# Router rows of the token ranks by chunk, and picks and digits in other waits, in an eleven-stage kernel on one core

## The chip, the cores and the metric

The kernel runs on one core of one Trainium2 chip. The metric is the time on the device in microseconds (us). The profiler records one execution; its engines are called PE (TensorE matmul), PEld (TensorE weight load), DVE (VectorE), ACT (ScalarE), POOL (GpSimd) and SP (SyncE).

## The reference, cut to what matters

Two sequences (B = 2) of 1024 image and 128 text tokens of width 64 pass through four layers, each a token mixer and a feed-forward part with residuals. The change lies around the second feed-forward (`L0_ffn`), which sends only the tokens with the largest router weight through its MLP, and touches work for the last graph layer (`L2_ffn`), which selects edges.

```python
def _L0_ffn_ref(x, attention_mask, wr, br, w1, b1, w2, b2):
    weights = (jnp.einsum('bsd,do->bso', x, wr) + br)[..., 0]
    k = max(1, int(CAPACITY * s)); kk = k - 1 if k > 1 else 1
    _, idx = jax.lax.top_k(weights, k)
    sel_idx = idx[:, :kk]
    ...
    h = jax.nn.gelu(jnp.einsum('bkd,dh->bkh', sel, w1) + b1)
    y = jnp.einsum('bkh,hd->bkd', h, w2) + b2
    y = y * w_sel[..., None]
    ...
    return processed + x

h = h + _L0_ffn_ref(_layernorm(h, axis=-1), ...)
h = h + _L1_attn_ref(_layernorm(h, axis=-1), ...)   # a linear scan over the tokens
h = h + _L1_ffn_ref(_layernorm(h, axis=-1), ...)    # argmax router, 32 experts
h = h + _L2_attn_ref(_layernorm(h, axis=-1), ...)   # a complex linear scan
h = h + _L2_ffn_ref(_layernorm(h, axis=-1), ..., L2_ffn_edge_index)  # edges among 262144
```

## The kernel before, in words

Everything stays in SBUF. Tokens lie in nine blocks of 128 (KB = 9), in three chunks of 384 tokens (NCH = 3); both batches lie side by side, so a transposed chunk (`XF`) holds batch 0 in partitions 0 to 63 and batch 1 in 64 to 127. The slices `own[0]` and `own[1]` are these halves. The program is one hand-written instruction stream per engine, ordered by semaphores; there is no planner. What stands next in an engine's stream is what runs next on it.

The stages around the change, in order:

- **Layernorm 3** (DVE, ACT). PE turns X by chunk (`turn`, L1538), ACT copies each turned chunk to `XF` (L467).
- **Router rows** (L1698 to L1704). For each batch PE multiplies the router weights `wr`, repeated in all columns, with the batch's half of `XF`, one product of 384 columns per chunk, two passes each. The result goes to six PSUM banks (`WBANK`: 3, 4, 5 for batch 0, then 6, 7, 0). All six products stand behind one wait for the three XF copies, batch 0 first; after a batch's third product `wrow_ready` rises. ACT copies the six tiles to `WROW` (the tensor `SA`), batch by batch (L577).
- **Columns** (L1707). After all six copies PE transposes 18 one-row pieces into one PSUM bank, raises `wcol_ready`, and DVE copies them (L1132) as `WC`, which raises `wcol_used`.
- **Ranks** (L1147 to L1152). DVE compares each row with each of its tokens' weights and counts, for seven of nine blocks; ACT does blocks 1 and 7 after it has done its part of the MLP (L589 to L592). PE starts the MLP's products (L1560) on `wcol_used`. At L1157 DVE takes in ACT's counts.
- **The first scan** (L1177 to L1180). After layernorm 4, PE and ACT produce the forces (L1751, L612) in `SA`; DVE scans them in 22 update steps of three operations. Then PE multiplies the states (L1744, `y_ready`), DVE adds a bias (L1214), ACT takes GELU and sigmoid (L617, L620), and layernorm 5 follows (from L1220). Its router (PE, L1735) is awaited by DVE at L1228.

Work for the graph layer is put into DVE's waits. `pick_last(n)` does the next n of 96 picks on the flagged edges: a MAX8 takes the eight largest of a segment of 128 (L882), a MATCH_REPLACE8 strikes them out (L880); picks 0 to 15, 32 to 47 and 64 to 79 are MAX8, the others MATCH_REPLACE8. Each raises `picked_out`; from pick 16 on, a pick waits for the one 16 before it. Before the change 20 picks lie in the first stage, 26 behind the scan powers, 34 behind layernorm 3, 16 behind layernorm 4. `edge_digits()` (L893 to L900) turns the picked keys to digits in seven operations and stands behind the first scan. POOL waits for all 96 picks and then adds `e_last` to `e_key` over 2048 columns (L427, in the tensor `gam`), which raises `keys_ready`; DVE and ACT wait for that before they start on the expert layer's edges and hidden tiles, at about 251 us. Next in POOL's stream is the residual of layernorm 6.

Of the kernel before, what the change touches and what calls it, by code (L numbers as in the profile page):

```python
# [9 lines left out]
B, D = 2, 64  # L10
# [5 lines left out]
CH = 384  # L16
NCH = N // CH
BC = CH // P
# [26 lines left out]
SEG, SEG_TOP = 128, 24  # L45
SEGS = EC // SEG
# [45 lines left out]
def build(nc, xT, txt, gammaT, edges, weights, out):  # L92
    ctx = ExitStack()
    with ctx:
        def sb(name, shape, dt=F32):
            return ctx.enter_context(nc.sbuf_tensor(name, shape, dt))

        def sem(name):
            return ctx.enter_context(nc.semaphore(name))


        ps = ctx.enter_context(nc.psum_tensor("ps", [P, 8, 512], F32))
# [7 lines left out]
        XF = sb("XF", [P, N])  # L110
# [31 lines left out]
        def w(name, rows=slice(0, P)):  # L142
            at, width = COLS[name]
            return W_all[rows, at:at + width]
# [6 lines left out]
        own = (slice(0, D), slice(D, P))  # L151
# [16 lines left out]
        WBANK = ((3, 4, 5), (6, 7, 0))  # L168


        def flat(t):
            return t[:, :, :, :].rearrange("p k b d -> p (k b) d")
# [15 lines left out]
        turned, xf_ready = sem("turned"), sem("xf_ready")  # L188
# [114 lines left out]
        def turn_chunks(u):  # L303
# [19 lines left out]
        wrow_ready, wrow_copied, wcol_ready, wcol_used, ranks_ready = (sem(n) for n in (  # L323
            "wrow_ready", "wrow_copied", "wcol_ready", "wcol_used", "ranks_ready"))
# [133 lines left out]
        def _(act):  # L458
            step = Chain(act, act_step)

            def input_to_channels(t, scale=None, bias=None):

                for c in range(NCH):
                    act.wait_ge(turned, NCH * t + c + 1)
                    dst, src = XF[:, c * CH:(c + 1) * CH], ps[:, c, 0:CH]
                    if scale is None:
                        nc.scalar.activation(dst, src, ACT.Copy).then_inc(xf_ready, 1)  # L467
                    else:
                        nc.scalar.activation(dst, src, ACT.Identity, bias=bias, scale=scale).then_inc(xf_ready, 1)
# [101 lines left out]
            squares()  # L571
            root(then=ACT.Gelu_apprx_tanh)
            input_to_channels(2)
            for b in range(B):
                act.wait_ge(wrow_ready, b + 1)
                for c in range(NCH):
                    nc.scalar.activation(WROW[:, b, c * CH:(c + 1) * CH], ps[:, WBANK[b][c], 0:CH], ACT.Identity,  # L577
                                         bias=w("br"), scale=1.0).then_inc(wrow_copied, 1)
            mlp(1, 2, ACT.Gelu_apprx_tanh, w("f_b1"))
# [123 lines left out]
            for n in range(AHEAD + 1, NCH * E2):  # L703
                c = (n - AHEAD) // E2
# [58 lines left out]
        def _(dve):  # L763
# [19 lines left out]
            def statistics(src, arrive=None):  # L783

                for c in range(NCH):
                    q = slice(2 * BC * c, 2 * BC * (c + 1))
                    if arrive:
                        arrive(c)
                    link(V.reduce_sum(st[:, 0, q], src[:, q], AX.X))  # L789
                    V.scalar_tensor_tensor(flat(XC)[:, q], bc(st[:, 0, q], D), -1.0 / D, src[:, q],  # L790
                                           ALU.mult, ALU.add).then_inc(centred_ready, 1)
                    if c:
                        square_sum(c - 1)
                square_sum(NCH - 1)
                norms[0] += 1
# [16 lines left out]
            def layernorm(src, dst, n, arrive=None):  # L812

                statistics(src, arrive)
                inverse_root(st[:, 3, :])
                scaled(dst, flat(XC), n, D)
# [21 lines left out]
            def out_psum():  # L838
                return ps[:, 0:NCH, 0:CH]
# [29 lines left out]
            picks = [0]  # L869

            def pick_last(n):

                for i in range(picks[0], picks[0] + n):
                    j, replace, k = i // (2 * SEGS), i // SEGS % 2, i % SEGS
                    segment = e_last[:, k * SEG:(k + 1) * SEG]
                    top = cand[:, k * SEG_TOP + 8 * j:k * SEG_TOP + 8 * j + 8]
                    if i >= SEGS:
                        dve.wait_ge(picked_out, i + 1 - SEGS)
                    if replace:
                        V.match_replace(segment, top, segment, 0.0).then_inc(picked_out, 1)  # L880
                    else:
                        V.max(top, segment).then_inc(picked_out, 1)  # L882
                picks[0] += n
# [7 lines left out]
            def edge_digits():  # L891

                link(V.tensor_scalar(cand_i, cand, -1.0, None, ALU.add))  # L893
                link(V.tensor_scalar(cand_j, cand_i, 12, NLO - 1, ALU.logical_shift_right, ALU.bitwise_and))
                link(V.tensor_scalar(cand_i, cand_i, 18, None, ALU.arith_shift_right))
                link(V.tensor_copy(digit_hi, cand_i))
                link(V.tensor_copy(digit_lo, cand_j))
                dve.wait_ge(weights_in[4], 16)
                link(V.tensor_copy(ident_b[:, :], w("ident")))
                link(V.tensor_copy(digit_values[:, :, :], bc(w("iota128")[:, 0:NLO], 2)))  # L900
# [118 lines left out]
            for b in range(B):  # L1019
                rows = slice(b * D, (b + 1) * D)  # L1020
# [47 lines left out]
            for b in range(B):  # L1068
                rows = slice(b * D, (b + 1) * D)
# [56 lines left out]
            dve.wait_ge(weights_in[2], 16)  # L1126
            dve.wait_ge(residual_ready, 2)
            layernorm(flat(H), flat(X), 3, arrive=after_mlp(0))
            pick_last(34)
            dve.wait_ge(wcol_ready, 1)  # L1130
            WC = st[:, 5, :]
            V.tensor_copy(WC, ps[:, 1, 0:Q]).then_inc(wcol_used, 1)  # L1132
# [70 lines left out]


            layernorm(flat(H), flat(X), 4)
            pick_last(16)
            assert picks[0] == 2 * SEGS * (SEG_TOP // 8)
            dve.wait_ge(force_ready, 2 * NCH)
            scan(0)
            edge_digits()  # L1210
            out3 = out_psum().rearrange("p c (q d) -> p c q d", d=D)
            for c in range(NCH):
                dve.wait_ge(y_ready, c + 1)
# [8 lines left out]


            layernorm(flat(H), flat(X), 5, arrive=after_silu)
            dve.wait_ge(router_ready, 1)
            lv = LG[:, :, :].rearrange("p k (b e) -> p (k b) e", b=B)
            for c in range(NCH):
# [145 lines left out]
            own, far, top = node_w[:, 1, 0, :, :], node_w[:, 1, 1, :, :], node_w[:, 2, 0, :, :]  # L1373
# [10 lines left out]
            own, far = node_w[:, 0, 0, :, :], node_w[:, 0, 1, :, :]  # L1384
# [144 lines left out]
        def _(pe):  # L1529
            MM = nc.tensor.matmul  # L1530
# [69 lines left out]
            for i, name in enumerate(("tok_Wq", "tok_Wk")):  # L1600
                for th in range(2):
                    last = MM(ps[:, 2 * i + th, :], w(name), XF[:, th * 512:(th + 1) * 512], start=True, stop=True)
            last.then_inc(tok_proj, 1)
            for k in range(IB):
                last = MM(ps[:, 4 + k // 4, (k % 4) * P:(k % 4 + 1) * P], XF[:, k * P:(k + 1) * P], w("tok_Wv"), start=True, stop=True)
# [23 lines left out]
            for i in range(2):  # L1629
                pe.wait_ge(kept_copied, i + 1)  # L1630
                for k in range(4 * i, 4 * i + 4):
                    last = MM(ps[:, i, (k % 4) * P:(k % 4 + 1) * P], T2_flat[:, k * P:(k + 1) * P], w("tok_Wo"), start=True, stop=True)
# [13 lines left out]
            for t in range(2):  # L1646
                last = MM(bank[:, 128 + t * D:128 + (t + 1) * D], w("WvT"), w("Wo")[:, t * D:(t + 1) * D], start=True, stop=True)
# [4 lines left out]
            for c in range(NCH):  # L1652
                last = MM(ps[0:D, c, 0:CH], WK[:, :], XF[:, c * CH:(c + 1) * CH], start=True, stop=True)
            last.then_inc(klog_ready, 1)
            for c in range(NCH):
                for j in range(BC):
                    last = MM(ps[:, 3 + c, j * D:(j + 1) * D], XF[:, (BC * c + j) * P:(BC * c + j + 1) * P], WQ[:, :],
                              start=True, stop=True)
            last.then_inc(qlog_ready, 1)
            pe.wait_ge(knorm_ready, 1)  # L1660
            for c in range(NCH):
                for j in range(BC):
                    k = BC * c + j
                    last = nc.tensor.transpose(ps[:, c, j * D:(j + 1) * D], NF[0:D, k * P:(k + 1) * P], ident[0:D, 0:D])
            last.then_inc(kturned, 1)
            pe.wait_ge(kt_ready, 1)
            for k in range(KB):
                last = MM(ps[:, 6, 0:D], blk(Z, k), KT[:, k, :], start=k == 0, stop=k == KB - 1)
            last.then_inc(ut_ready, 1)
            pe.wait_ge(uts_ready, 2)  # L1670
            for b in range(B):
                rows = slice(b * D, (b + 1) * D)
                for t in range(2):
                    last = MM(ps[:, 7 * b, t * HR:(t + 1) * HR], w("WxD", rows)[:, t * P:(t + 1) * P], UTs[rows, :],
                              start=True, stop=True)
# [4 lines left out]
            for b in range(B):  # L1680
                for t in range(2):
                    last = MM(ps[b * HR:(b + 1) * HR, 6, 128:128 + D], KX[:, b, t, :], WVO[:, t, :], start=t == 0, stop=t == 1)
            last.then_inc(m_ready, 1)
            pe.wait_ge(mb_ready, 2)
            for c in range(NCH):
                pe.wait_ge(qf_ready, c + 1)
                for j in range(BC):
                    k = BC * c + j
                    last = MM(ps[:, c, j * P:(j + 1) * P], NF[0:D, k * P:(k + 1) * P], MB[:, :], start=True, stop=True)
# [4 lines left out]

            pe.wait_ge(weights_in[2], 16)
            turn(2, 3, X)
            pe.wait_ge(xf_ready, 3 * NCH)
            for b in range(B):  # L1698
                rows = slice(b * D, (b + 1) * D)
                for c in range(NCH):  # L1700
                    last = MM(ps[:, WBANK[b][c], 0:CH], w("wr", rows), XF[rows, c * CH:(c + 1) * CH], start=True, stop=True)
                last.then_inc(wrow_ready, 1)
            pe.wait_ge(wrow_copied, 2 * NCH)
            for k in range(KB):  # L1704
                for b in range(B):
                    q = 2 * k + b
                    last = nc.tensor.transpose(ps[:, 1, q:q + 1], WROW[0:1, b, k * P:(k + 1) * P], ident[0:1, 0:1])  # L1707
# [451 lines left out]
```

## Time and profile before

| | before |
|---|---|
| median of 3 runs | 631.1 us (630.46 to 632.36) |
| the profiled execution | 631.09 us |
| its span | 629.3 us |
| mean granted TensorE clock | 0.78 of full speed |
| PE busy | 388.4 us (62%) |
| PEld busy | 217.8 us (35%) |
| DVE busy | 431.8 us (69%) |
| ACT busy | 262.0 us (42%) |
| POOL busy | 79.4 us (13%) |

The page gives busy shares over the whole span; the kernel is a chain of stages in which the engines take turns, so a share says little by itself. In a timeline a row is: start, duration, engine, line, operation, output <- inputs, shapes, count, and in brackets the idle time of the engine before it with what ended that. Rows of the same line that follow one another are merged; the duration is then that from the first start to the last end. A busy window shows PE's granted clock as a share of full speed: 1.00 is 2.4 GHz and 0.50 is 1.2 GHz.

### The profile page before, as it was taken

What the parts mean: (1) busy time and instruction counts of PE and PEld (TensorE: products, weight loads), DVE (VectorE), ACT (ScalarE), POOL (GpSimd) and SP (SyncE); (2) the same over time, 40 slices, a digit from 0 to 9 for tenths busy, and PEclk for the clock granted to TensorE, in tenths of its full rate; (3) what the DMA queues carried; (4) which work ended last, traced back from release to release, by engine and by line L of the source; (5) the groups of instructions that cost most, each with busy time, mean ns of one, the idle gap of its engine ahead of it and who ended that gap; (6) DMA issues with size and microseconds to landing.
All of it is one profiled execution on the core that took longest, in us unless ns stands there. A gap on an engine that the chain in (4) does not pass through costs nothing.

```text
span 629.3 us, 7210 instructions
## 1 busy us (share of the span) xinstructions
PE 388.4 (62%) x2295; PEld 217.8 (35%) x2296; DVE 431.8 (69%) x1075; ACT 262.0 (42%) x546; POOL 79.4 (13%) x54
## 2 busy tenths in 40 slices
PE   5995535838230034976044884897368678766997
PEld 2223335323020033424033663554122345544332
DVE  0888986997998965979975598996756455542000
ACT  2002224635832041643001785772445356732554
POOL 0000540310012000003000353552000000000000
PEclk9998655857756575997565798799669799966999
DMA  8900000000000000000000000000000000000001
GB/s 347 406 2 0 1 0 1 2 1 0 0 2 0 0 1 0 1 1 2 0 0 0 2 0 0 0 0 2 2 0 2 0 1 1 1 1 2 0 14 25
DMA packets 7343, 12.83 MB, mean 20 GB/s; under 512 B 4112, under 2 KB 4112, under 8 KB 6928
## 3 DMA queue, kind: packets, MB, share of 16 engines
q1 hardware_dynamic: 7312, 12.45, 5.2%
q8 instruction: 15, 0.25, 0.2%
q14 instruction: 16, 0.13, 0.1%
HBM read 11.84 MB, written 0.59 MB: 20 GB/s over the span
## 4 chain that ended last, share of the span: by engine, by line
PE 34%; DVE 21%; issue 9%; ACT 5%; POOL 3%; POOLq 0%; DVEq 0%; ACTq 0%
PE ps L1560 5%; PE ps L1833 4%; PE ps L1578 4%; DVE SA L1177 4%; POOL G L435 3%; DVE SA L1178 3%; PE ps L1538 2%; DVE SA L1180 2%; PE ps L1947 2%; PE ps L1744 2%; PE ps L1987 2%; PE ps L1735 1%; PE ps L1976 1%; DVE st L789 1%; PE ps L1896 1%
## 5 line engine op out<-in xcount | busy, mean ns | idle before, releaser
L511 ACT ACTIVATE G<-ps,weights_sb 128x384 f32<-128x384 f32 x96 | 50.3, 578 | 40.4 <-PE ps L1563 29.7
L1538 PE MATMUL ps<-weights_sb,X 128*128 128x128 f32 x63 | 15.2, 425 | 64.8 <-DVE X L809 64.8
L1560 PE MATMUL ps<-XF,weights_sb 64*128 64x384 f32 x192 | 47.3, 576 | 0.3 <-DVE st L1132 0.3
L1744 PE MATMUL ps<-weights_sb,SA 128*128 128x128 f32 x54 | 11.0, 356 | 55.3 <-DVE SA L1180 55.3
L479 ACT ACTIVATE T<-XC 128x384 f32<-128x384 f32 x27 | 14.0, 521 | 72.5 <-DVE XC L790 72.4
L1578 PE MATMUL ps<-G,weights_sb 128*64 128x384 f32 x192 | 42.5, 522 | 1.4 <-ACT G L511 1.4
L1833 PE MATMUL ps<-G 128*128 128x360 f32 x96 | 35.0, 508 | 10.8 <-POOL G L447 10.7
L1526 DVE TENSOR_TENSOR H<-ps,H 128x384 f32<-128x384 f32 x3 | 1.7, 558 | 49.7 <-PE ps L1585 49.7
L1538 PEld LDWEIGHTS ps<-weights_sb,X 128*128 128x128 f32 x63 | 12.5, 225 | 66.2 <-issue 43.3
L960 DVE TENSOR_TENSOR gam<-gam,digit_values 128x864 bf16<-128x864 bf16 (+1 forms) x30 | 32.8, 1137 | 0.0
L1807 PE MATMUL ps<-parts,ring 128*128 128x72 bf16 (+1 forms) x288 | 28.2, 251 | 4.4 <-ACT ring L651 4.0
L1744 PEld LDWEIGHTS ps<-weights_sb,SA 128*128 128x128 f32 x54 | 9.9, 267 | 56.5 <-DVE SA L1180 56.5
L1177 DVE SCALAR_TENSOR_TENSOR SA<-SA,powers 128x2 f32<-128x2 f32 (+14 forms) x44 | 24.8, 563 | 3.9 <-ACT SA L612 2.1
L1833 PEld LDWEIGHTS ps<-G 128*128 128x128 f32 x96 | 18.2, 202 | 20.8 <-ACT G L675 10.8
L997 DVE TENSOR_TENSOR ring<-ps,gam 128x512 f32<-128x512 f32 x32 | 20.6, 686 | 6.8 <-PE ps L1614 6.3
L1807 PEld LDWEIGHTS ps<-parts,ring 128*128 128x128 bf16 x288 | 21.0, 102 | 11.9 <-issue 4.0
L1560 PEld LDWEIGHTS ps<-XF,weights_sb 64*128 64x128 f32 x192 | 16.3, 204 | 25.2 <-ACT G L511 16.6
L447 POOL TENSOR_TENSOR G<-PR,PT 128x720 f32 (+1 forms) x12 | 21.4, 1784 | 20.8 <-PE ps L1833 14.5
L435 POOL TENSOR_TENSOR G<-G 128x360 f32<-128x360 f32 x24 | 21.0, 877 | 22.2 <-DVE G L1296 22.2
L1294 DVE TENSOR_TENSOR G<-ps,PT 128x576 f32<-128x576 f32 x24 | 18.1, 754 | 8.3 <-PE ps L1807 7.5
L647 ACT ACTIVATE ring<-ps,weights_sb 128x512 bf16<-128x512 f32 x24 | 16.4, 682 | 15.9 <-PE ps L1796 15.6
L1728 PE MATMUL ps<-weights_sb,Z 128*128 128x128 f32 x27 | 6.5, 427 | 22.1 <-DVEq L1444 11.6
(412 smaller groups left out, 977.6 us busy)
## 6 DMA issues: line engine op xcount, KB each, us to landing
gam<-gammaT SPq DMA_DIRECT2D x2, 2048.0 KB, 13.1
G<-edges SPq DMA_DIRECT2D x2, 1024.0 KB, 11.9
weights_sb<-weights SPq DMA_DIRECT2D x1, 1385.0 KB, 15.8
weights_sb<-weights SPq DMA_DIRECT2D x1, 955.5 KB, 13.2
weights_sb<-weights SPq DMA_DIRECT2D x1, 900.0 KB, 12.0
weights_sb<-weights SPq DMA_DIRECT2D x1, 867.0 KB, 12.2
out<-H SPq DMA_DIRECT2D x6, 96.0 KB, 1.8
XF<-xT SPq DMA_DIRECT2D x1, 512.0 KB, 4.2
```

What stands on the lines that cost most here:

```text
L435: nc.gpsimd.tensor_tensor(product[u][:, :, :, 0:NT // 2], product[u][:, :, :, 0:NT // 2], product[u][:, :, :, NT // 2:NT], ALU.add).then_i ...
L447: nc.gpsimd.tensor_tensor(outer[u], e_w[:, at, :].unsqueeze(3).broadcast_to([P, GRP, FEAT, NT]), dst_hi_oh[:, at, :].unsqueeze(2).broadcas ...
L511: nc.scalar.activation(held_hidden(n, b), hidden_bank(n, b), func, bias=bias[:, j:j + 1]).then_inc(g_ready[m], 1)
L960: V.tensor_tensor(onehot, pairs[:, at, :].unsqueeze(2).broadcast_to(shape), digit_values[:, 0:width, :].unsqueeze(1).broadcast_to(shape), ...
L997: V.tensor_tensor(ring[:, u % 4, :], ps[:, u % 4, :], gam[:, j, th * 512:(th + 1) * 512], ALU.mult).then_inc(decay_ready, 1)
L1177: link(V.scalar_tensor_tensor(SA[:, :, dst], SA[:, :, src], p0, SA[:, :, dst], ALU.mult, ALU.add))
L1538: last = nc.tensor.transpose(ps[:, c, j * P:(j + 1) * P], blk(src, BC * c + j), ident)
L1560: last = MM(hidden_bank(n, b), w(w1, own[b])[:, j * P:(j + 1) * P], XF[own[b], at], start=True, stop=gate is None)
L1578: last = MM(ps[own[b], OUT_BANK[c], 0:CH], w(w2)[:, j * D:(j + 1) * D], held_hidden(n, b), start=j == 0 and not bias, stop=j == J - 1)
L1744: last = MM(ps[:, c, j * P:(j + 1) * P], x[:, at:at + P], m, start=i == 0, stop=i == len(pairs) - 1)
L1807: last_mm = MM(ps[:, 2 * s + t, a * NT:b * NT], turned_oh[s][:, (i * GRP + t) * P:(i * GRP + t + 1) * P], parts[:, k, a:b, :].rearrange("p ...
L1833: last_mm = MM(ps[:, 7, 0:FEAT * NT], dst_lo_oh[u][:, t, :], outer[u][:, t, :, :].rearrange("p f t -> p (f t)"), start=False, stop=False, ...
```

## The change

The router rows are computed, copied and turned chunk by chunk, batches alternating, with a wait per chunk in place of one for all. Of the 34 picks behind layernorm 3, 14 stay; 24 (in place of 16) stand behind layernorm 4, and 12 behind the first scan, in the place of `edge_digits()`, which moves behind layernorm 5, ahead of the wait for the router. With the last pick moves the time at which POOL is released for L427. Nothing is computed differently.

```diff
@@ scalar
-            for b in range(B):
-                act.wait_ge(wrow_ready, b + 1)
-                for c in range(NCH):
+            for c in range(NCH):
+                act.wait_ge(wrow_ready, c + 1)
+                for b in range(B):
                     nc.scalar.activation(WROW[:, b, c * CH:(c + 1) * CH], ps[:, WBANK[b][c], 0:CH], ACT.Identity,
                                          bias=w("br"), scale=1.0).then_inc(wrow_copied, 1)
@@ vector
             layernorm(flat(H), flat(X), 3, arrive=after_mlp(0))
-            pick_last(34)
+            pick_last(14)
             dve.wait_ge(wcol_ready, 1)
...
             layernorm(flat(H), flat(X), 4)
-            pick_last(16)
-            assert picks[0] == 2 * SEGS * (SEG_TOP // 8)
+            pick_last(24)
             dve.wait_ge(force_ready, 2 * NCH)
             scan(0)
-            edge_digits()
+            pick_last(12)
+            assert picks[0] == 2 * SEGS * (SEG_TOP // 8)
...
             layernorm(flat(H), flat(X), 5, arrive=after_silu)
+            edge_digits()
             dve.wait_ge(router_ready, 1)
@@ tensor
             turn(2, 3, X)
-            pe.wait_ge(xf_ready, 3 * NCH)
-            for b in range(B):
-                rows = slice(b * D, (b + 1) * D)
-                for c in range(NCH):
-                    last = MM(ps[:, WBANK[b][c], 0:CH], w("wr", rows), XF[rows, c * CH:(c + 1) * CH], start=True, stop=True)
+            for c in range(NCH):
+                pe.wait_ge(xf_ready, 2 * NCH + c + 1)
+                for b in range(B):
+                    last = MM(ps[:, WBANK[b][c], 0:CH], w("wr", own[b]), XF[own[b], c * CH:(c + 1) * CH], start=True, stop=True)
                 last.then_inc(wrow_ready, 1)
-            pe.wait_ge(wrow_copied, 2 * NCH)
             for k in range(KB):
+                pe.wait_ge(wrow_copied, 2 * (k // BC) + 2 if k < 2 * BC else 2 * NCH)
                 for b in range(B):
                     q = 2 * k + b
                     last = nc.tensor.transpose(ps[:, 1, q:q + 1], WROW[0:1, b, k * P:(k + 1) * P], ident[0:1, 0:1])
```

## Rows read from the trace of the kernel before

**Rows 1.** The page: the clock in 40 slices, and the chain's shares by engine.

```profile
PEclk9998655857756575997565798799669799966999
...
PE 34%; DVE 21%; issue 9%; ACT 5%; POOL 3%; POOLq 0%; DVEq 0%; ACTq 0%
```

**Rows 2.** Timeline, 134 to 152 us, all engines: start, us, what [idle before].

```profile
134.76 2.15 PE L1538 MATMUL ps<-weights_sb,X 128*128 128x128 f32 x9 [10.46 <-DVE X L809]
...
135.58 0.49 DVE L882 MAX8 PT<-G 128x8 f32<-128x128 f32 x2
...
135.67 1.77 ACT L467 ACTIVATE XF<-ps 128x384 f32<-128x384 f32 x3 [0.43 <-PE ps L1538]
...
137.50 4.97 PE L1701 MATMUL ps<-XF,weights_sb 64*128 64x384 f32 x12 [0.58 <-ACT XF L467]
...
140.15 3.18 DVE L882 MAX8 PT<-G 128x8 f32<-128x128 f32 x16
...
141.74 2.94 ACT L577 ACTIVATE SA<-ps,weights_sb 128x384 f32<-128x384 f32 x6 [4.29 <-PE ps L1701]
...
144.74 1.87 PE L1707 MATMUL ps<-weights_sb,SA 1*128 1x1 f32 x18 [2.27 <-ACT SA L577]
146.65 0.18 DVE L1132 COPY st<-ps 128x18 f32<-128x18 f32 x1 [3.31 <-PE ps L1707]
...
146.88 2.93 PE L1560 MATMUL ps<-XF,weights_sb 64*128 64x384 f32 x8 [0.27 <-DVE st L1132]
...
149.74 1.55 PE L1578 MATMUL ps<-G,weights_sb 128*64 128x384 f32 x4
```

**Rows 3.** Busy windows (PE, PEld, DVE, ACT, POOL, clock): the ranks.

```profile
147.00:172.27 25.27, 13.54 (x57) 4.67 (x57) 25.27 (x88) 19.19 (x36) 0.00 (x0) 0.77 0.00 0
```

**Rows 4.** Timeline, start of the first scan.

```profile
189.00 4.50 POOL L427 TENSOR_TENSOR gam<-gam,G 128x2048 f32<-128x2048 f32 x1 [1.67 <-DVE G L880]
...
191.00 3.71 DVE L1177 SCALAR_TENSOR_TENSOR SA<-SA,powers 128x1152 f32<-128x1152 f32 x1 [2.08 <-ACT SA L612]
```

**Rows 5.** Timeline of DVE, start of the second scan.

```profile
294.68 1.42 DVE L1177 SCALAR_TENSOR_TENSOR SA<-SA,powers 128x1152 f32<-128x1152 f32 x1 [0.37 <-ACT SA L636]
```

**Rows 6.** Timeline, from the first scan's end to layernorm 5.

```profile
219.26 0.81 DVE L1180 SCALAR_TENSOR_TENSOR SA<-SA,powers 128x575 f32<-128x575 f32 x1
...
222.22 0.23 DVE L900 CAST digit_values<-weights_sb 128x128 bf16<-128x128 f32 x1
...
223.16 0.56 DVE L1214 TENSOR_TENSOR T<-ps,bcd 128x384 f32<-128x384 f32 x1 [0.72 <-PE ps L1744]
...
226.08 0.56 DVE L1214 TENSOR_TENSOR T<-ps,bcd 128x384 f32<-128x384 f32 x1 [0.78 <-PE ps L1744]
...
229.19 0.56 DVE L1220 TENSOR_TENSOR T<-Z,T 128x384 f32<-128x384 f32 x1 [2.55 <-ACT T L620]
```

**Rows 7.** Durations by line (ns, least/median/most): L1560 in 146.8:149, all of L1701.

```profile
L1560 PE MATMUL ps<-XF,weights_sb x8: 844/844/1002, 146.9 to 149.0; 64*128 64x384 f32 x8
...
L1701 PE MATMUL ps<-XF,weights_sb x12: 482/844/1005, 137.5 to 142.0; 64*128 64x384 f32 x12
```

**Rows 8.** Busy windows of one us around the clock's rise; the clock is the sixth value.

```profile
140.40:141.40 1.00, 1.00 (x6) 0.65 (x3) 1.00 (x7) 0.00 (x0) 0.00 (x0) 0.50 0.00 0
141.40:142.40 1.00, 1.00 (x4) 0.19 (x1) 1.00 (x6) 0.66 (x2) 0.00 (x0) 0.87 0.00 0
```

**Rows 9.** Timelines of ACT and DVE, end of the ranks.

```profile
171.12 0.19 ACT L592 ACTIVATION_READ_ACCUMULATOR T<-XC 128x1 f32 x1
...
172.37 0.24 DVE L1157 TENSOR_SCALAR st<-smaller 128x2 f32<-128x2 f32 x2
```

**Rows 10.** Timeline, an add with PSUM beside a POOL operation.

```profile
354.22 0.88 POOL L435 TENSOR_TENSOR G<-G 128x360 f32<-128x360 f32 x1 [1.34 <-DVE G L1296]
...
354.49 0.75 DVE L1294 TENSOR_TENSOR G<-ps,PT 128x576 f32<-128x576 f32 x1
```

**Rows 11.** Timeline of DVE, the wait for the expert router.

```profile
245.86 0.89 DVE L1228 TENSOR_TENSOR LG<-ps,weights_sb 128x192 f32<-128x192 f32 x3 [6.09 <-PE ps L1735]
```

## The prediction

> **What bounds the kernel now.** I read the page first: its chain goes by turns through TensorE (34%), VectorE (21%) and the rest [rows 1], so no engine is the limit as a whole and a step counts where it ends a wait. Next I read the timeline of the three stretches that the diff touches, engine by engine, looking at who is idle and who releases whom.
>
> Stretch one is the routing of the third block, 134 to 147 us [rows 2]. The reader should see a ladder on which nothing overlaps: nine transposes of X end at 136.92, the last of three XF copies at 137.44; only then do the twelve passes of the row products run, 137.50 to 142.47 (six products of two passes; both batches have the same wait). ScalarE sits idle until 141.74, copies six tiles in 2.94 us, and TensorE starts its 18 one-row transposes at 144.74, after the last copy. VectorE has done 34 picks by 143.33 and is idle 3.31 us until 146.65. From there it is never idle for the 25.27 us of the ranks [rows 3], and the rest of the kernel hangs on that; so what wcol_ready gains goes onto the chain.
>
> Stretch two is the wait for the forces and the first scan: the last of 16 picks releases GpSimd's 4.50 us addition on gam at 189.00, and the scan's first operation starts at 191.00, in the middle of it. It takes 3.71 us [rows 4]; the same shape in the second scan takes 1.42 [rows 5]. The 3.71 end at 194.71, which is 1.21 after GpSimd's end at 193.50: VectorE was held until GpSimd was through. Stretch three is the wait for the token product after the scan [rows 6].
>
> **Part 1, row products, copies and turns by chunk.** No instruction is added or removed: 12 passes, 6 copies, 18 transposes; PE gets ten more waits (three in place of one, nine in place of one) and ACT one. What moves is the overlap. Chunk 0 of XF is copied by about 136.2 (the first of three from 135.67) while PE still transposes, so PE bounds its start: nine transposes in 2.15 us, each 0.42 long, make a pitch of 0.21, so the next form could start at 136.71. The trace has one change of array shape under load: from the last half-row pass (146.88 + 0.80 + 2 x 0.64 = 148.96) to the next form at 149.74 it is 0.78 in place of 0.64 [rows 2, 7]. I add these 0.14: 136.85. How long does a chunk take with its batches in the two row halves? The later layer does just that: eight passes in 2.93 us, that is pairs at a pitch of 0.80 once and then 0.64, each 0.84 long, at the granted clock of 0.50 [rows 2, 7]. So chunk 0 is done at 136.85 + 0.80 + 0.84 = 138.49, chunk 1 at 139.77, chunk 2 at 141.05. In the old order batch 0 alone took six passes in one half: 137.50 + 0.80 + 4 x 0.64 + 0.84 = 141.70, which is when ScalarE was released; batch 1 ran mostly beside it. Two copies for chunk 0 and two for chunk 1 (0.47 pitch) fit before 141.05. The last two go 141.09 to 142.16, against 144.68 before. Of the transposes (18 in 1.87 us, so 0.10 each and 0.24 long [rows 2]), 12 can go from 140.85 to 142.05, the last six from 142.21: 5 x 0.10 + 0.24, to 142.95. VectorE's copy starts at 143.0 in place of 146.65: **3.6 us**.
>
> That is one end. The other: the clock went from 0.50 to full only at about 141.65 [rows 8], after PE had worked since 137.50, with a break of 0.58 before that. The new order closes the break, so the clock may rise earlier. If it is full from 138.3 on, the six copies bound it: 138.3 + 5 x 0.47 + 0.6 = 141.2, and six transposes at twice the pace make 141.75: 4.9 us. Less than 3.6 would need the first chunk to start later than it can. I take **4.0**: nearer to the row as it stands, with some credit for the break.
>
> The Trainium skill, "TensorEngine Tiling (Array Packing)", Key Properties, speaks against an early start: a change of tiling mode drains the array. By it chunk 0 would wait for 136.92, 0.07 later than in my sum, and so would the sum.
>
> VectorE now has 14 picks there (2 MAX8, 12 MATCH_REPLACE8 at 0.26: 34 took 135.58 to 143.33, of which 16 replaces took 4.1 [rows 2]) and is done by 139.2. This costs nothing, the wait covers it; kept at 34, it would be 0.3 late for 143.0. Then who is late next? The fourth MLP and ScalarE's four rank columns start from the same release and move along. ScalarE ends them at 171.30, VectorE wants them at 172.27 [rows 9]: 0.97 us of slack. A later rise of the clock in that MLP could use up this slack; I let it cost 0 to 1 and take 0.
>
> **Part 2, picks.** 20 picks leave stretch one; 8 go before the first scan, 12 behind it. Before the scan there are now 24: 8 replaces x 0.26 + 16 MAX8 x 0.20 (16 in 3.18 [rows 2]) = 5.3 us; the 16 replaces that ended at 189.0 began at about 184.7, so the 24 end at about 190.0 on the old times, against the scan's start at 191.00 [rows 4]. Hidden with 1.0 to spare; without that cover the extra would be 8 x 0.20 = 1.6. The waits in them are on picks 16 earlier and hold nothing. Behind the scan 12 replaces take 3.1 us, from 220.07 to 223.2, where VectorE waited until 223.16 [rows 6] anyway. The first add may be 0.1 late; the third, at 226.08, is what counts, and it waits for PE. Cost 0.
>
> **Part 3, GpSimd's addition moves with the last pick.** It waits for all 96, so it leaves 189.00 and comes at about 223.3 (old times), until 227.8. The scan's first operation shrinks to its free length: 3.71 - 1.42 = **2.3 us** gained, on the chain. What does it hit now? Three adds of PSUM and one SBUF row; an operation of that kind (354.49, 0.75 us) ran beside GpSimd's 354.22 to 355.10 and ended at 355.24; held until 355.10, its 576 columns could not have been done in 0.14 [rows 10]. The next operation with two SBUF tensors is L1220 at 229.19 [rows 6], 1.4 behind GpSimd's end. On GpSimd the next in the queue is the residual of layernorm 6, a whole layer later, and keys_ready is wanted only behind L1228 at 245.86 [rows 11]. Cost 0; if the adds are held, see rival A.
>
> **Part 4, digits.** Seven operations, from the scan's end at 220.0 to 222.45 [rows 6], 2.5 us, go into a wait of 6.09 us for the router's products [rows 11]. Cost 0, without the cover 2.5.
>
> **Sum**, against the profiled run of 631.09 us (span 629.3, so 1.8 around it; the median of three is 631.1, the same): 4.0 + 2.3 = 6.3, so **624.8 us**. Ends of the terms: 3.6 - 1.0 + 2.3 = 4.9 and 4.9 + 2.3 = 7.2, so 623.9 to 626.2. Everything behind also meets the clock's changes at other points (the PEclk line swings between 5 and 9 all along [rows 1]); the three times of before lie 1.9 apart. I give that 2 us either way: 621.9 to 628.2.
>
> **Rivals.** A: GpSimd's addition holds the three adds as it held the scan. They would start at 227.8 rather than end at 226.64, three at 0.48 pitch end at 229.3: 2.7 lost, so 6.3 - 2.7 = 3.6 gained, 627.5. For it: the held scan [rows 4]. Against: the unharmed add, where one operand is in PSUM too [rows 10]. 6%. The Trainium skill, "SBUF — State Buffer", SBUF: two separate sides, is against it too: it names VectorE operations with two SBUF inputs, or in a two-port mode, as those that are locked out.
> B: the ranks don't hang on wcol alone; ScalarE's slack goes and more behind it, and part 1 brings half, 2.0: 626.8. For: 0.97 us is thin. Against: both start from one release. 10%.
> C: the chunk order does nothing, because PE already overlaps the batches (12 passes in 4.97 us where one after the other would be 7.7). Then only 2.3 stay: 628.8. Against: ScalarE's release at 141.74 fits batch 0's sixth pass, not the first. 3%.
> D, slower: the clock. The two passes of a product are 844 ns long at the half clock and 482 at the full one [rows 7], 1.75 times. If, after the shift, 11 us of the PE-bound work behind 254 us that now has the full clock met the half clock, it would take 8.2 us more: the gain and 1.9, so 633.0. Point of decision: 6.3 / 0.75 = 8.4 us of such work makes zero. Against: the same shift can as well win, and the PEclk line shows both levels all along [rows 1]. 2%.
>
> **Chances.** Forecast 79%, B 10, A 6, C 3, D 2. About 0.3% (1.9 us) is what a measurement can tell from no change. Faster by more, below 629.2: all but D and part of C, 0.95; within 0.3%: 0.03; slower: 0.02. The range takes in A and B.
>
> **What would show it.** After: L1701 starts before 137 and L577 right after its second pair; L1132 3.6 to 4.9 earlier with VectorE idle about 4 before it; first L1177 at 1.4, not 3.7; GpSimd's L427 after the first scan with L1214 at 0.56; idle before L1228 about 3.6 in place of 6.09. Wrong if L577 still waits for the last product, if L1214 or L1220 is long, or if VectorE is idle at L1157.

## The result, and the profile after

The changed kernel takes 625.43 us (median of five, 623.52 to 625.97), the one before 631.1 (five runs, 630.23 to 632.36). The ratio is 0.9899, 95% interval 0.9881 to 0.9916, so about 6.4 us less (5.3 to 7.5); the medians alone lie 5.7 apart. Here and below a difference in us is worked out from the ratio where one is given. The forecast was 624.8. The profiled execution took 625.97 us, its span is 624.2; against the 631.09 of before that is 5.1.

The timeline of the changed kernel in stretch one, columns as before. Start from the first transpose of X, 135.20 here and 134.76 before, since this execution came 0.44 later to this point, ahead of anything that the change touches.

```profile
135.20 2.15 PE L1539 MATMUL ps<-weights_sb,X 128*128 128x128 f32 x9 [10.78 <-DVE X L809]
...
137.28 3.92 PE L1701 MATMUL ps<-XF,weights_sb 64*128 64x384 f32 x12
...
138.98 1.05 ACT L577 ACTIVATE SA<-ps,weights_sb 128x384 f32<-128x384 f32 x2 [1.10 <-PE ps L1701]
...
140.26 2.04 ACT L577 ACTIVATE SA<-ps,weights_sb 128x384 f32<-128x384 f32 x4 [0.23 <-PE ps L1701]
...
141.13 0.90 PE L1707 MATMUL ps<-weights_sb,SA 1*128 1x1 f32 x12
...
142.36 0.53 PE L1707 MATMUL ps<-weights_sb,SA 1*128 1x1 f32 x6 [0.33 <-ACT SA L577]
...
142.93 0.18 DVE L1132 COPY st<-ps 128x18 f32<-128x18 f32 x1 [3.30 <-PE ps L1707]
```

Here the reader sees the ladder of [rows 2] folded: the products start 2.08 us after the first transpose (2.74 before), ScalarE copies the first chunk after 1.10 us of waiting in place of 4.29, and twelve transposes are done before the last copy ends at 142.30. From the first transpose to the column copy it is 7.73 us, before 146.65 - 134.76 = 11.89: 4.16 less.

The timelines of VectorE and GpSimd, scan and token product, answer to [rows 4] and [rows 6]:

```profile
187.24 1.42 DVE L1177 SCALAR_TENSOR_TENSOR SA<-SA,powers 128x1152 f32<-128x1152 f32 x1 [1.04 <-ACT SA L612]
...
217.06 0.55 DVE L1214 TENSOR_TENSOR T<-ps,bcd 128x384 f32<-128x384 f32 x1
...
217.22 4.52 POOL L427 TENSOR_TENSOR gam<-gam,G 128x2048 f32<-128x2048 f32 x1 [33.63 <-DVE G L880]
...
219.53 0.56 DVE L1214 TENSOR_TENSOR T<-ps,bcd 128x384 f32<-128x384 f32 x1 [1.92 <-PE ps L1744]
220.87 0.56 DVE L1214 TENSOR_TENSOR T<-ps,bcd 128x384 f32<-128x384 f32 x1 [0.78 <-PE ps L1744]
223.98 0.56 DVE L1220 TENSOR_TENSOR T<-Z,T 128x384 f32<-128x384 f32 x1 [2.55 <-ACT T L620]
...
240.65 0.62 DVE L1229 TENSOR_TENSOR LG<-ps,weights_sb 128x192 f32<-128x192 f32 x2 [3.59 <-PE ps L1735]
```

The scan's first operation fell from 3.71 to 1.42 us. GpSimd's addition now runs from 217.22 to 221.74. The first of the three adds reaches into it, the other two lie wholly inside it, and all keep their 0.55 to 0.56. The digits have gone into the wait before the router, of which 3.59 us are left of 6.09 [rows 11].

The lead over the kernel before can be read point by point: 3.72 at the column copy, 3.76 at the scan's start, 6.05 behind its first operation, and only 5.21 at the third add (220.87 against 226.08). It stays at 5.21 to the router. Behind that it varies: read at the reciprocal of each later layernorm (L801) it is 4.42 at the least (327.55 against 331.97) and 6.02 at the most (556.51 against 562.53), and it is 5.1 at the end.

### The profile page after: what moved, and what is told of

Read it like the earlier page. It is cut to its first block, busy times and chain, and to the rows that moved or that the text cites. A ratio compares the mean times of both kernels' runs of the same rounds, so it can differ in the third digit from the quotient of the medians.

```text
span 624.2 us, 7209 instructions
## 1 busy us (share of the span) xinstructions
PE 387.9 (62%) x2295; PEld 218.0 (35%) x2296; DVE 429.3 (69%) x1075; ACT 261.9 (42%) x546; POOL 79.2 (13%) x54
## 4 chain that ended last, share of the span: by engine, by line
PE 35%; DVE 21%; issue 9%; ACT 5%; POOL 3%; POOLq 0%; DVEq 0%; ACTq 0%
PE ps L1561 5%; PE ps L1833 4%; PE ps L1579 4%; DVE SA L1177 4%; POOL G L435 3%; DVE SA L1178 3%; PE ps L1539 2%; DVE SA L1180 2%; PE ps L1947 2%; PE ps L1744 2%; PE ps L1987 1%; PE ps L1735 1%; PE ps L1976 1%; DVE st L789 1%; PE ps L1896 1%
## 5 line engine op out<-in xcount | busy, mean ns | idle before, releaser
L1177 DVE SCALAR_TENSOR_TENSOR SA<-SA,powers 128x2 f32<-128x2 f32 (+14 forms) x44 | 22.5, 510 | 3.1 <-ACT SA L612 1.0
## 6 DMA issues: line engine op xcount, KB each, us to landing
G<-edges SPq DMA_DIRECT2D x2, 1024.0 KB, 12.3
```

The source lines that it names most:

```text
L1177: link(V.scalar_tensor_tensor(SA[:, :, dst], SA[:, :, src], p0, SA[:, :, dst], ALU.mult, ALU.add))
```

## Experiments

### The order alone

```diff
 (kernel before)
+ products, row copies and turns by chunk, as in the change
  pick_last(34) ... pick_last(16) ... scan(0); edge_digits()
```

> The kernel before with the chunk order of products, copies and turns alone; picks stay 34 and 16, the digits stay behind the scan, and so GpSimd's addition still falls on the scan's first operation. Theory (two separate causes): the column copy L1132 is limited by the 34 picks rather than by the transposes, so it starts about 3.6 to 4.0 us earlier than before counted from X, the first scan operation still takes 3.7 us, and the time is 627.3 us (3.8 less than before). Rival C (the row halves overlapped already, so the order brings nothing): 631 us, with ScalarE idle about 4 us before its first row copy. Rival (the picks were the wait): nothing either, 631, and VectorE not idle before L1132.

Measured: 627.91 us against 632.34 for the kernel before, ratio 0.9947 (0.9928 to 0.9966), 3.4 us less. The kernel before was measured beside each group of experiments on the same chip, so its time is not always 631.1, and ratios are compared rather than times. VectorE's timeline:

```profile
140.34 3.19 DVE L882 MAX8 PT<-G 128x8 f32<-128x128 f32 x16
143.44 0.16 DVE L1132 COPY st<-ps 128x18 f32<-128x18 f32 x1
...
187.86 3.62 DVE L1177 SCALAR_TENSOR_TENSOR SA<-SA,powers 128x1152 f32<-128x1152 f32 x1 [2.17 <-ACT SA L612]
```

The column copy has no wait before it: the 34 picks end as it starts. X's first transpose is at 134.95 there, so it comes 8.49 us behind, 3.40 less than before and 0.76 more than with 14 picks. In this execution the last transpose was done at 142.34, so the picks stood 1.1 us in the way. The scan is still held. Rival C and the rival of the picks both fall: the order works alone.

### The moves alone

```diff
 (kernel before, rows batch by batch)
-pick_last(34) ... pick_last(16) ... scan(0); edge_digits()
+pick_last(14) ... pick_last(24) ... scan(0); pick_last(12) ... edge_digits() behind layernorm 5
```

> The kernel before with the picks at 14, 24 and 12 and the digits behind layernorm 5, rows in the old order. Theory: no gain from fewer picks at the column copy (VectorE idles about 7.7 us there instead of 3.3), the first scan operation falls from 3.7 to 1.4 us because GpSimd's addition comes after the scan; 628.8 us, 2.3 less than before. Rival (the moved additions and digits cost as much elsewhere): 631. Rival (fewer picks shorten the first wait as well): 4 us or more less, 627 or lower.

Measured: 629.59 us, ratio 0.9960 (0.9947 to 0.9974), 2.5 less.

```profile
147.18 0.18 DVE L1132 COPY st<-ps 128x18 f32<-128x18 f32 x1 [7.39 <-PE ps L1708]
...
191.60 1.42 DVE L1177 SCALAR_TENSOR_TENSOR SA<-SA,powers 128x1152 f32<-128x1152 f32 x1 [1.15 <-ACT SA L612]
```

Twenty picks fewer only made VectorE idle for 7.39 us in place of 3.31; the whole gain is at the scan. The two halves add up within the intervals: 3.4 and 2.5 are 5.9, the change has 6.4; the order alone pays the picks' 0.76 on top.

### Only GpSimd's addition moved

```diff
             pool.wait_ge(picked_out, 2 * SEGS * (SEG_TOP // 8))
+            pool.wait_ge(scan_ready, 2)
```

> The kernel before with one line more: GpSimd waits for the end of the first scan before it adds to e_key. VectorE's and TensorE's streams are those of before. Theory (GpSimd's operation holds VectorE's first scan operation): that operation takes 1.4 us in place of 3.7, and the time is 628.8, as in the run with the moves alone. Rival (the operation is slow for its own reasons, a cold start or ScalarE's writes to the same tensor): it stays at 3.7 and the time at 631.1.

Measured: 631.72 us, ratio 0.9996 (0.9983 to 1.0009): nothing. Timeline of VectorE and GpSimd:

```profile
191.11 1.42 DVE L1178 SCALAR_TENSOR_TENSOR SA<-SA,powers 128x1152 f32<-128x1152 f32 x1 [2.17 <-ACT SA L613]
...
217.82 0.36 DVE L894 TENSOR_SCALAR gam<-PT 128x384 int32<-128x384 f32 x1
218.05 4.53 POOL L428 TENSOR_TENSOR gam<-gam,G 128x2048 f32<-128x2048 f32 x1 [30.71 <-DVE SA L1181]
218.21 4.58 DVE L895 TENSOR_SCALAR gam<-gam 128x384 int32<-128x384 int32 x1
...
224.54 1.49 DVE L1215 TENSOR_TENSOR T<-ps,bcd 128x384 f32<-128x384 f32 x3
```

The scan's first operation is at 1.42 with VectorE's and TensorE's programs untouched, so GpSimd's operation did hold it. But of the 2.3 us that I expected from it at most 1.1 came: the same addition now holds a digit operation, 4.58 us for one that takes 0.36, and the adds come late. I had expected it to hold only operations with two SBUF tensors; this one has a single input. Its end, 222.79, is 0.21 behind GpSimd's 222.58. It is the digits' move that makes the new place free.

### The digits stay

```diff
             scan(0)
             pick_last(12)
+            edge_digits()
 ...
             layernorm(flat(H), flat(X), 5, arrive=after_silu)
-            edge_digits()
```

> The changed kernel, but the seven digit operations stay behind the first scan, behind the 12 picks, so they start together with GpSimd's addition. Theory, after the run in which only the addition was moved (there a digit operation of one int32 input took 4.2 us more): the second digit operation is held until GpSimd's end, the three adds come after 223.5 in place of 217 to 221, and the time is 3 to 4 us more than the changed kernel, 629. Rival (only the 2.4 us of the digits themselves count, as in my prediction's price without cover): the third add is at most 1 us late, 626.

Measured: 630.42 us, ratio 0.9976 (0.9964 to 0.9988). That is 1.5 us less than before, so 4.9 more than the changed kernel.

```profile
216.63 4.55 POOL L427 TENSOR_TENSOR gam<-gam,G 128x2048 f32<-128x2048 f32 x1 [33.55 <-DVE G L880]
...
216.86 4.55 DVE L894 TENSOR_SCALAR gam<-gam 128x384 int32<-128x384 int32 x1
...
223.15 1.49 DVE L1215 TENSOR_TENSOR T<-ps,bcd 128x384 f32<-128x384 f32 x3
```

The hold is there again, and the three adds start at 223.15, where the changed kernel begins its third at 220.87. At layernorm 5 this execution is 3.9 us behind the changed kernel, counted from layernorm 4; the rest of the 4.9 comes further on and is not traced. Either way the prediction's price for the digits without cover, 2.5 us, was too low, since it had no hold in it.

### GpSimd's operation doubled

```diff
             pool.wait_ge(picked_out, 2 * SEGS * (SEG_TOP // 8))
+            nc.gpsimd.tensor_tensor(e_flag, e_flag, e_last, ALU.mult).then_inc(pool_step, 1)
+            pool_steps[0] += 1
+            pool.wait_ge(pool_step, pool_steps[0])
```

> The changed kernel with a second, useless GpSimd operation of the same size ahead of the addition on gam, so that GpSimd works from about 217.1 to 226.2 us on the execution's own times. Theory (only operations with two SBUF tensors are held): the three adds of PSUM keep 0.56 us, but L1220, due at 224.0, is held until GpSimd is through and L1220 looks about 2.2 to 2.8 us long; time 2.2 more than the changed kernel, 627.6. Rival A (PSUM adds are held too): the first add looks 4 us long or longer. Rival (nothing is held there): no change, 625.4.

Measured: 628.17 us, ratio 0.9942 (0.9921 to 0.9964), 2.7 more than the changed kernel. Timelines:

```profile
216.07 4.52 POOL L427 TENSOR_TENSOR PR<-PR,G 128x2048 f32<-128x2048 f32 x1 [33.54 <-DVE G L883]
217.59 0.56 DVE L1217 TENSOR_TENSOR T<-ps,bcd 128x384 f32<-128x384 f32 x1 [1.13 <-PE ps L1747]
218.93 0.56 DVE L1217 TENSOR_TENSOR T<-ps,bcd 128x384 f32<-128x384 f32 x1 [0.78 <-PE ps L1747]
...
220.67 4.50 POOL L430 TENSOR_TENSOR gam<-gam,G 128x2048 f32<-128x2048 f32 x1
222.04 3.55 DVE L1223 TENSOR_TENSOR T<-Z,T 128x384 f32<-128x384 f32 x1 [2.56 <-ACT T L623]
```

In one picture both kinds: adds with an operand in PSUM run beside GpSimd at 0.56, the first product of two SBUF tensors is held until GpSimd's 225.17. It is held for 3.0 us where I expected 2.2 to 2.8, because this execution came to it at 222.04, 1.9 earlier than the changed kernel. The cover of part 3 was thus real and 2.2 us wide (221.74 to 223.98); twice the operation outruns it.

### Turns that wait for all copies

```diff
-                pe.wait_ge(wrow_copied, 2 * (k // BC) + 2 if k < 2 * BC else 2 * NCH)
+                pe.wait_ge(wrow_copied, 2 * NCH)
```

> The changed kernel, but the 18 one-row transposes wait for all six row copies as before the change. Theory: the column copy comes later by the twelve transposes that then stand behind the last copy, 12 x 0.07 to 0.10 us, so 0.8 to 1.2 us; 626.4 us against 625.4. Rival (the transposes were hidden or the gain is all from the products and copies): no difference, 625.4.

Measured: 626.77 us, ratio 0.9918 (0.9900 to 0.9937), 1.2 us more than the changed kernel. The two intervals overlap, so the times alone do not show a difference. The timeline does:

```profile
138.56 2.94 ACT L577 ACTIVATE SA<-ps,weights_sb 128x384 f32<-128x384 f32 x6 [1.05 <-PE ps L1701]
...
141.55 1.27 PE L1707 MATMUL ps<-weights_sb,SA 1*128 1x1 f32 x18 [1.75 <-ACT SA L577]
142.86 0.18 DVE L1132 COPY st<-ps 128x18 f32<-128x18 f32 x1 [3.60 <-PE ps L1707]
```

From the last copy's end to the column copy it is 1.36 us (141.50 to 142.86), in the changed kernel 0.63 (142.30 to 142.93). The turns by chunk are worth 0.7 of the 4.2; the rest is the products and copies. In this execution the clock rose earlier and the six copies run without a gap, which is the upper end that the prediction had worked out: the column copy is 8.03 behind the first transpose, and 0.7 less would be 7.3, a gain of 4.6.

### TensorE kept busy ahead of the token product

```diff
+            pe.wait_ge(dve_step, warm_from[0])          # a step on the scan's way down
+            for n in range(6):
+                MM(ps[:, 7, 0:CH], w("WB"), XF[:, 0:CH], start=True, stop=True)
             pe.wait_ge(scan_ready, 2)
```

> The changed kernel with six useless products on TensorE (bank 7, not read) from the middle of the first scan's way down, about 8 us before its end. Theory (the gain that is missing behind the scan is the clock's): the granted clock is full when the token product starts, its 36 passes take about 4.1 us in place of 6 to 7, the sixth-last add comes 2 us earlier, time 623.2. Rival (the missing part is something else, such as the late first add): the product is faster but layernorm 5 comes no earlier, 625.4.

Measured: 625.22 us, ratio 0.9898 (0.9880 to 0.9915), the changed kernel's. Busy windows (PE, PEld, DVE, ACT, POOL, then the clock), here of the changed kernel:

```profile
214.00:221.40 7.40, 6.76 (x36) 6.57 (x36) 4.70 (x28) 1.05 (x2) 4.18 (x1) 0.64 0.00 0
```

And of this one:

```profile
213.60:218.00 4.40, 4.29 (x36) 4.09 (x36) 4.08 (x27) 0.71 (x2) 1.16 (x1) 1.00 0.00 0
```

The token product went from 6.76 to 4.29 us. It began 0.39 earlier (213.68 against 214.07), so its end leads by 2.86. But follow two later points, the first gate copy of the expert layer (L599) and the second add behind its MLP (L1244, here L1249). Changed kernel, then this one:

```profile
246.98 0.49 ACT L599 ACTIVATE gate_b<-ps 128x384 bf16<-128x384 f32 x1 [10.59 <-PE ps L1728]
...
271.34 0.56 DVE L1244 SCALAR_TENSOR_TENSOR H<-ps,H 128x384 f32<-128x384 f32 x1 [0.69 <-PE ps L1586]
```

And with TensorE kept busy:

```profile
244.22 0.49 ACT L599 ACTIVATE gate_b<-ps 128x384 bf16<-128x384 f32 x1 [10.59 <-PE ps L1733]
...
269.64 0.56 DVE L1249 SCALAR_TENSOR_TENSOR H<-ps,H 128x384 f32<-128x384 f32 x1 [1.74 <-PE ps L1591]
```

The lead is 2.76 us at the gates and 1.70 behind the MLP. From the MLP's start the granted clock was 0.50 for 4.0 us here (245.4 to 249.4), and for 1.8 in the changed kernel (248.2 to 250.0). At the end of the program the lead is 0.6 (spans of 623.6 and 624.2), of which 0.39 were there ahead of the product, and the two ratios are the same. So my theory holds for the place (the clock sets the product's length), and fails for the total: the later stages returned nearly all of it. One of them, the MLP, was followed to the clock; the others were not.

### A faster version: GpSimd's other operations moved

```diff
             pool.wait_ge(inside_ready, 1)
-            for other, op in ((e_flag, ALU.mult), (e_flag, ALU.add)):
-                nc.gpsimd.tensor_tensor(e_key, e_key, other, op).then_inc(pool_step, 1)
...
             residual(2, flat(T2), row(w("a_b2")), also=True)
+            pool.wait_ge(picked_out, 21)
+            inside(ALU.mult)          # e_key *= e_flag
             residual(3, flat(H), flat(X))
+            inside(ALU.add)           # e_key += e_flag
```

> The changed kernel with GpSimd's two earlier operations on e_key (4.5 us each, at 77.6 to 86.7 us) moved to where VectorE does picks or waits: the first behind pick 21, the second behind the residual of layernorm 3. Theory (a GpSimd operation holds VectorE's two-tensor and one-tensor SBUF forms): L1032 falls from 3.28 to 0.2 us, L1036 from 3.42 to 0.7 to 1.3, 5.2 to 5.8 us less in sum, time 620.0; picks keep their pace of 0.26 and 0.20 beside GpSimd. Rival (these were slow for another reason): same as the changed kernel, 625.4. Rival (picks are held too): VectorE late at the first MLP's end by up to 4.5 us, 624 or more.

Measured: 618.62 us against 631.9 for the kernel before, ratio 0.9805 (0.9783 to 0.9826), 12.3 less than before and 5.9 less than the changed kernel. The timeline of VectorE in the changed kernel, then here:

```profile
78.81 3.28 DVE L1032 TENSOR_TENSOR small<-small,BK 64x1 f32<-64x1 f32 x1
...
83.84 3.42 DVE L1036 TENSOR_SCALAR NF<-NF,small 64x1152 f32<-64x1152 f32 x1
```

And in this version:

```profile
78.40 0.15 DVE L1036 TENSOR_TENSOR small<-small,BK 64x1 f32<-64x1 f32 x1
...
80.31 0.81 DVE L1040 TENSOR_SCALAR NF<-NF,small 64x1152 f32<-64x1152 f32 x1
```

An operation on 64 single numbers had taken 3.28 us, of which 3.13 were the hold. The picks beside GpSimd's moved operation at 115.6 kept 0.26 each.

One step further, GpSimd's first two operations wait for the masked key tiles:

```diff
+            pool.wait_ge(kxs_ready, 4)
             pool.wait_ge(norm_ready, NCH * 2)
```

> The last kernel (both inside operations of GpSimd later) and besides GpSimd's first two operations (the a_bo residual, at 67.6 to 75 us) wait until VectorE has masked the key tiles (kxs_ready), about 91 us there. Theory: the two VectorE operations over 2048 int32 columns, L888 and L889, fall from 4.1 and 4.2 us to about 2.2 each, 4.0 less, of which TensorE's products give back about 0.3; in turn the first attended chunk waits about 1 us for GpSimd. Net 2.2 to 2.7 less than the last kernel, 616.2. Rival (nothing ahead of L1031 counts, it waits for TensorE): no gain there and 1 us lost, 619.6.

Measured: 617.18 us against 632.1, ratio 0.9760 (0.9740 to 0.9779). The two int32 operations and GpSimd's two beside them, in the changed kernel:

```profile
67.98 3.15 POOL L413 TENSOR_TENSOR T<-XC,st 128x1152 f32<-128x1152 f32 x1 [67.03 <-DVE Z L809]
69.19 4.08 DVE L888 SCALAR_TENSOR_TENSOR PR<-G,PR 128x2048 f32<-128x2048 int32 x1
...
71.21 4.15 POOL L416 TENSOR_TENSOR T<-T,weights_sb 128x1152 f32<-128x1152 f32 x1
...
73.31 4.20 DVE L889 SCALAR_TENSOR_TENSOR gam<-G 128x2048 f32<-128x2048 int32 x1
```

And in this version:

```profile
68.51 2.29 DVE L893 SCALAR_TENSOR_TENSOR PR<-G,PR 128x2048 f32<-128x2048 int32 x1
70.84 2.29 DVE L894 SCALAR_TENSOR_TENSOR gam<-G 128x2048 f32<-128x2048 int32 x1
...
87.49 2.12 POOL L414 TENSOR_TENSOR T<-XC,st 128x1152 f32<-128x1152 f32 x1 [86.54 <-DVE KX L1080]
...
89.69 2.23 POOL L417 TENSOR_TENSOR T<-T,weights_sb 128x1152 f32<-128x1152 f32 x1
```

The hold works both ways: GpSimd's two operations also took longer beside VectorE's, 3.15 and 4.15 us for 2.12 and 2.23. In the changed kernel the ends alternate, GpSimd 71.13, VectorE 73.27, GpSimd 75.36, VectorE 77.51: each of the last three ends 2.1 us behind the end of the other engine's operation, where alone it takes 2.2 to 2.3.

By the ratios this kernel takes 2.8 us less than the last one. Two further steps brought nothing that can be told from it:

```diff
+ row copies shared: ScalarE batch 0, VectorE batch 1 between its picks (8, 3, 3)
```

> The last kernel, and the row copies are shared: ScalarE copies batch 0's rows, VectorE batch 1's between its picks (8, then 3 and 3), where it idled 3.3 us in the changed kernel. Theory (behind the last product only one copy each is left, not two): the column copy starts 0.4 to 0.5 us earlier counted from X; time 0.4 less than the last kernel, which is at the edge of what can be told. Rival (VectorE is late with its copies because of the picks): the column copy up to 0.5 us later.

Measured: 617.29 us, ratio 0.9744 (0.9718 to 0.9769). The rival was right: VectorE copies chunk 2 only at 132.42, behind its three picks, and the column copy is 7.96 us behind the first transpose where it was 7.40. (0.38 of that lie ahead of the last six turns, the rest in the turns, which met a slower clock in this execution, 0.77 us for 0.59.)

```diff
+ the six useless products during the first scan, on top of that
```

> The last kernel with the six useless products during the first scan. Theory (after the run with them alone: 2.4 us won at the token product, of which the clock took 1.9 back in the expert layer, which then started further ahead of its rise): 0 to 0.8 us less than the last kernel. Rival (the giving back was chance): 2.4 us less.

Measured: 615.81 us, ratio 0.9736 (0.9716 to 0.9756), the lowest of all; within its interval the same as the two before it. By the ratios it is 0.5 us less than the last kernel, so the rival's 2.4 did not come.

## Why the prediction was right, point by point

**Part 1** was forecast at 4.0 us between ends of 3.6 and 4.9, and measured 4.16 in the profile; alone it brought 3.4 us, since the 34 picks then stand 0.76 in its way, where I had worked out 0.3. The start of the products was right to 0.01 (I had 136.85 on the old times, plus 0.44), so the start at 136.92, which the sentence on a change of mode gave, did not come; the ends of products are modelled in the profile, so this does not show whether the array drained. What lies above the lower end is the clock, as the sum had allowed: it rose about 140.8 here, 5.6 us after the first transpose of X, and 6.9 after it in the kernel before [rows 8]. Busy window of the changed kernel:

```profile
140.20:141.20 1.00, 1.00 (x7) 0.21 (x4) 0.00 (x0) 0.94 (x2) 0.00 (x0) 0.71 0.00 0
```

Which point between the ends an execution gets changes from run to run (in the experiment on the turns the rise came at about 138.3, 3.5 us after the first transpose), so the 4.0 was a choice and that it fell so close is partly luck.

**Part 2**, no gain from fewer picks by themselves: right, 7.39 us idle. The 24 picks before the scan end at 186.2, 1.04 ahead of it, as forecast.

**Part 3** was forecast at 2.3 us and measured 2.29 at the operation. Rival A is refuted: the adds kept 0.56 us beside GpSimd, in the changed kernel and in the run with its operation doubled. The reason I gave was incomplete, though. I had counted only operations with two SBUF tensors as held. The digit operations with one int32 input (4.58 for 0.36) and L1036 with one float input (3.42 for 0.81) are held too; picks and adds from PSUM are not. The Trainium skill, "SBUF — State Buffer", SBUF: two separate sides, names such a second kind, VectorE's two-port modes. The held one-tensor operations fit it, though no row here shows the mode that an operation ran in. The prediction had cited this in rival A and did not apply it to the digits. The sum came out because the change moves the digits out of the way, which I had priced at no more than their own 2.5 us; that part of being right was luck.

**Part 4**: right, 3.59 us of the wait are left. **Rival B** (ScalarE's slack) did not come: VectorE's idle time before L1157 stayed at 0.1 us, and ScalarE was done with its rank columns at 166.91, 1.7 ahead of L1157 at 168.65 (the slack was 0.97 before). **Rival C** is refuted by the order alone. **Rival D** did not come either.

**What is missing in the profiled pair.** The ratio of the runs fits the sum (6.4 against 6.3), but the two profiled executions lie only 5.1 apart. Parts 1 and 3 give 4.16 + 2.29 = 6.45 between them. Of this 0.44 went to the later arrival of the changed kernel's execution, and 0.84 to the clock, which I had only as a margin of 2 us. The leads say where: 6.05 us behind the scan's first operation, 5.21 at the third add. Busy windows of the kernel before, then of the changed one:

```profile
220.10:222.00 1.90, 1.87 (x9) 1.87 (x9) 1.73 (x6) 0.00 (x0) 0.00 (x0) 0.50 0.00 0
222.00:224.00 2.00, 2.00 (x13) 2.00 (x13) 0.97 (x3) 0.24 (x1) 0.00 (x0) 0.61 0.00 0
224.00:226.60 2.60, 2.04 (x19) 1.85 (x17) 1.08 (x2) 0.80 (x2) 0.00 (x0) 1.00 0.00 0
```

And the changed kernel:

```profile
218.00:219.00 1.00, 1.00 (x7) 1.00 (x6) 0.00 (x0) 0.17 (x1) 1.00 (x1) 0.50 0.00 0
219.00:221.40 2.40, 1.83 (x15) 1.64 (x14) 1.09 (x2) 0.52 (x1) 2.40 (x1) 0.94 0.00 0
```

Before, the product began at 220.13 and the clock rose near 223.6 (0.61 over two us), 3.4 us into it; after, it began at 214.07 and the clock rose near 219.3, 5.2 into it. That is 1.8 us more at the half clock, and 0.84 of the gain gone. The run with TensorE kept busy confirms the cause at this place.

## What to carry to other kernels

A GpSimd operation on SBUF is not free because GpSimd is idle: see which VectorE operations fall into its time, and put it beside picks and operands in PSUM rather than beside two-tensor or fast one-tensor forms. A VectorE operation that takes several times what its shape takes elsewhere, and ends just behind a GpSimd operation, is the sign to look for. Work moved out of a full wait should be checked at its new place for whom it releases, since here the release of another engine was worth 2.3 us and the move itself nothing.

## What the runs showed of the hardware

- VectorE operations held until GpSimd's end: two SBUF tensors (3.71 for 1.42; 3.28 for 0.15 on 64 numbers; 3.55 for 0.56), one int32 SBUF tensor (4.58 for 0.36), one float SBUF tensor (3.42 for 0.81). Not held: MAX8 and MATCH_REPLACE8 (16 MAX8 in 3.19 us from 181.98 on, the first half of them beside GpSimd's residual, which ends at 183.59; 3.18 without it), adds with an operand in PSUM (0.56), and a COPY of one column (0.15 at 284.17, inside GpSimd's 283.53 to 286.14). The one-input TENSOR_SCALAR right behind that copy, over 48 columns, took 1.95 and ended 0.05 behind GpSimd, so such a hold is left in the changed kernel.
- The hold works both ways: GpSimd's operations of 2.12 and 2.23 us took 3.15 and 4.15 beside VectorE operations that had begun first, of one int32 SBUF tensor (L887) and of two (L888).
- Products in the two row halves already overlapped in the old order, but the release of ScalarE came only with one half's sixth pass; alternating the halves finished each pair 1.28 us after the last.
- A gain ahead of a stage can be partly lost to the clock: 0.84 us at the token product here; and of the 2.47 us that the busy TensorE won at that product, about 0.2 were left at the end of the profiled execution.
